# Attention in a token, attention and feed-forward tower: the last value products move from step 1 to step 2, and the maxima's products of five steps are dealt anew

## The edit

The sixth value block of a sequence moves from step 1 to step 2 of the next one, on TensorE and (its copy) on ScalarE. Place 1 of a step now lies between the two halves of its value block, and place 2 behind the second. The counts of steps 6, 14, 18, 19, 21 and 22 change; in step 6 the order of the products stays as it was, since its two products stood behind both halves before. Of all steps with values only step 14 has a product in place 1. The sum of the products stays at 48.

```diff
-LAST_VALUES_AT = 1
+LAST_VALUES_AT = 2
 MAX_AT = [(1, 0, 0, 0, 1), (1, 0, 0, 2, 0), (0, 0, 0, 0, 0), (1, 0, 0, 0, 1),
-          (1, 0, 0, 0, 0), (1, 0, 0, 0, 0), (2, 2, 0, 0, 0), (1, 0, 0, 0, 0),
+          (1, 0, 0, 0, 0), (1, 0, 0, 0, 0), (2, 0, 2, 0, 0), (1, 0, 0, 0, 0),
           (1, 0, 0, 1, 1), (1, 0, 0, 0, 0), (2, 0, 0, 1, 1), (1, 0, 0, 1, 1),
-          (1, 0, 0, 0, 0), (2, 0, 0, 0, 1), (1, 0, 2, 0, 0), (1, 0, 0, 0, 0),
-          (1, 0, 0, 2, 0), (2, 0, 0, 0, 0), (1, 0, 2, 0, 0), (0, 0, 0, 1, 1),
-          (0, 0, 0, 0, 1), (1, 0, 0, 0, 0), (1, 0, 1, 0, 0), (1, 0, 0, 0, 0)]
+          (1, 0, 0, 0, 0), (2, 0, 0, 0, 1), (1, 1, 1, 0, 0), (1, 0, 0, 0, 0),
+          (1, 0, 0, 2, 0), (2, 0, 0, 0, 0), (1, 0, 1, 0, 0), (1, 0, 0, 2, 1),
+          (0, 0, 0, 0, 1), (0, 0, 0, 0, 1), (1, 0, 0, 0, 0), (1, 0, 0, 0, 0)]
...
                     for i in range(2):
                         if s in VALUES_AT and main:
                             values(b, par, VALUES_AT.index(s), i)
                         if s == LAST_VALUES_AT and not first:
                             values(b - 1, 1 - par, 5, i)
-                    for place in (1, 2):
-                        max_products(place)
+                        max_products(1 + i)
```

## The computation

```python
def _L0_attn_ref(x, w_qkv, w_out):     # x: 16 sequences, 512 tokens, 192 wide; 12 heads of 16
    scale = W ** (-0.5)
    q, k, v = jnp.split(x @ w_qkv, 3, axis=2)          # v is not used
    attn_score = jnp.einsum('binh,bjnh->bijn', q, k) * scale
    attn_weight = jax.nn.softmax(attn_score, axis=2)
    out = jnp.einsum('bijn,bjnh->binh', attn_weight, k)
    return out.reshape(B, S, W) @ w_out

h = _L0_tok_ref(x, ...)
h = h + _L0_attn_ref(_layernorm(h), w_qkv, w_out)
h = h + _L0_ffn_ref(_layernorm(h), ...)
```

## The kernel as it stood

| | us |
|---|---|
| median of three runs | 1220.61 |
| the profiled execution, its own time | 1217.68 |
| its span in the trace | 1216.0 |
| TensorE busy, whole span | 1114.4 (92%) |
| VectorE busy | 856.9 (70%) |
| ScalarE busy | 722.6 (59%) |
| from 400 to 800 us: TensorE / VectorE / ScalarE busy | 393.73 / 312.67 / 277.01 |
| one maximum on VectorE (line 963), mean, x768 | 0.687 |
| one exponential on ScalarE (line 867), mean, x384 | 1.022 |
| h0 tiles of two successive sequences start at | 533.60 and 582.60 |

### Its profile

The page is one execution under the profiler, slowest core; times in us unless marked ns, Lnnn a source line. Parts: engine busy times, 40 slices in busy tenths (PEclk is TensorE's granted clock), DMA queues, the critical chain, the costliest instruction groups (busy, mean ns, idle before and its releaser), DMA issues.

```text
span 1216.0 us, 21451 instructions
## 1 busy us (share of the span) xinstructions
PE 1114.4 (92%) x6372; PEld 658.9 (54%) x6372; DVE 856.9 (70%) x1984; ACT 722.6 (59%) x991; POOL 429.2 (35%) x455
## 2 busy tenths in 40 slices
PE   1987479999999999999999999999998779999998
PEld 0875324344444444444444444544433469999998
DVE  4877578787777877877778778777773275555662
ACT  0663214666766766676667667666667555555552
POOL 7763460230212202202123022121201177777773
PEclk9999667999999999999999999999999989999999
DMA  6226381224133152251342424413302212222211
GB/s 191 79 61 207 97 174 55 91 80 131 62 97 121 63 130 93 80 139 52 104 115 67 130 84 85 133 50 106 106 27 85 77 45 86 89 81 78 78 52 40
DMA packets 95424, 113.12 MB, mean 93 GB/s; under 512 B 14289, under 2 KB 82608, under 8 KB 95376
## 3 DMA queue, kind: packets, MB, share of 16 engines
q1 hardware_dynamic: 91408, 103.08, 29.8%
q0 software_dynamic: 3968, 9.44, 2.8%
HBM read 66.07 MB, written 44.04 MB: 91 GB/s over the span
## 4 chain that ended last, share of the span: by engine, by line
PE 74%; DVE 10%; POOL 6%; issue 5%; ACT 4%; DMA 1%; ACTq 0%; SPq 0%; DVEq 0%
PE ps L1117 15%; PE ps L1086 12%; PE ps L1104 9%; PE ps L1429 8%; PE ps L1439 6%; DVE mx L963 5%; PE ps L1070 5%; POOL tok L301 5%; PE ps L1138 4%; PE ps L1050 3%; PE ps L1441 3%; PE ps L1125 2%; ACT wide L867 1%; PE ps L639 1%; PE ps L1061 1%
## 5 line engine op out<-in xcount | busy, mean ns | idle before, releaser
L963 DVE TENSOR_REDUCE mx<-ps 128x1 f32<-128x512 f32 x768 | 503.0, 687 | 146.5 <-PE ps L1086 141.9
L867 ACT ACTIVATE wide<-ps 128x1024 f32<-128x1024 f32 x384 | 381.4, 1022 | 57.1 <-PE ps L1104 55.6
L1117 PE MATMUL ps<-wide,kaug 128*32 128x512 f32 x1536 | 184.7, 598 | 1.1 <-ACT wide L867 1.1
L1086 PE MATMUL ps<-k_even,q_even 96*128 96x512 bf16 x384 | 144.4, 402 | 5.6 <-DVE mx L963 4.4
L1086 PE MATMUL ps<-wide 96*128 96x512 bf16 x384 | 137.5, 383 | 4.6 <-DVE mx L963 2.6
L767 POOL TENSOR_TENSOR rstd<-ve,half 128x2 f32<-128x2 f32 x32 | 23.8, 745 | 323.9 <-DVE ve L943 323.9
L775 POOL TENSOR_TENSOR rest<-x,part 128x512 f32<-128x512 f32 x48 | 55.6, 1158 | 229.7 <-ACT part L842 229.7
L1359 ACT ACTIVATE wide<-ps,b 128x512 f32<-128x512 f32 x96 | 66.8, 696 | 99.1 <-PE ps L1429 99.1
L1328 POOL TENSOR_TENSOR act_lo<-wide,act_hi 128x512 fp32r<-128x512 f32 x96 | 121.8, 1301 | 4.2 <-ACT act_hi L1362 4.2
L1429 PE MATMUL ps<-zc,w0c 128*128 128x512 f32 x480 | 120.7, 404 | 2.2 <-DVE zc L653 2.2
L1104 PE MATMUL ps<-wide 98*128 98x512 bf16 x384 | 113.8, 379 | 3.1 <-ACT wide L867 3.1
(11 more groups left out here) (149 smaller groups left out, 1608.8 us busy)
## 6 DMA issues: line engine op xcount, KB each, us to landing
parts_d<-part SPq DMA_DIRECT2D x48, 384.0 KB, 2.6
wide<-parts_d SPq DMA_DIRECT2D x288, 64.0 KB, 2.6
q_even<-parts_d SPq DMA_DIRECT2D x144, 64.0 KB, 2.9
k_even<-parts_d SPq DMA_DIRECT2D x144, 64.0 KB, 3.0
h_d<-h SPq DMA_DIRECT2D x16, 384.0 KB, 2.8
y_d<-z_or_y SPq DMA_DIRECT2D x16, 384.0 KB, 2.7
lnxb<-lnx_d SPq DMA_DIRECT2D x15, 383.2 KB, 4.1
lnx_d<-wide POOLq DMA_DIRECT2D x8, 384.0 KB, 11.3
```

The costliest lines, as they stand in the source:

```text
L867: act.activation(E[:, u % 2, s % 4, :, :], ps[:, 2 * (s % 2):2 * (s % 2) + 2, :], ACT.Exp, scale=SCALE).then_inc(a_exp, 1)
L963: dve.tensor_reduce(mx[:, k % NT, k // NT:k // NT + 1], ps[:, 4 + k % 2, :], AX_X, ALU.max, negate=True).then_inc(v_mx, 1)
L1086: pe.matmul(ps[:, 4 + k % 2, :], qs[par][0:ST, h, t * P:(t + 1) * P], ks[par][0:ST, h, :], start=True, stop=True).then_inc(t_mx, 1)
L1117: last = pe.matmul(ps[32 * j:32 * j + 32, 6, :], kaug[par][:, t, 4 * (u // 2) + j, :], E[:, u % 2, j, i, :], start=(t == 0), stop=(t == NT ...
```

## Timing with the edit

Change in run time: +0.15%.

The changed kernel takes 1222.18 us (median of 20 runs, 1221.06 to 1223.76) against 1220.74 us before (20 runs, 1219.23 to 1221.71): a ratio of 1.0015, 95% interval 1.0008 to 1.0021. By the medians it is slower by 1.4 us (1.0 to 2.6 us by the interval of the ratio), where 1218.0 was forecast.

The account below looks back on a forecast made before the run. TensorE was taken to bound the stage (busy 393.73 of 400 us). Gains of 0.29 and 0.05 less 0.05, 0.14 and 0.05 left 0.10 us per sequence, 0.25 at best; 0.18 x 14 = 2.5 us, giving 1218.0 us, range 1214.0 to 1222.0.

Parts of the forecast that it names:

- The gain: Steps 1 to 5: values moved to step 2 fill TensorE's 0.29 us stand; 0.05 lost, perhaps 0.05 gained from VectorE.
- waiting for the copy of h: Step 2: TensorE stands 0.29 us before the key transpose; with the values put there, this gap goes.
- lost cover: Step 1: without the values before them, the second h0 tiles may wait for the first copy, at most 0.05 us.
- VectorE's earlier norm: Steps 3 to 5: VectorE gets its second norm over a microsecond earlier, which may free another 0.05 us.
- The parting: Step 14: a product between the value blocks pays the values' start once more, 0.10 to 0.18 us, 0.14 in the sum.
- the way out: Step 14: at the first value block's end, perhaps as much again as the 0.09 us start of values.
- Step 19: Four products there; at 687 ns per maximum VectorE just keeps up, and 0.05 us was allowed.
- multiplied by fourteen: Whole attention loop: 0.18 us saved per sequence, times some fourteen that carry a later one's front work, 2.5 us.
- The way to the other side: Slower, 1223.4 us, if parted values cost about 0.3 us per handover and step 19's products waited 0.2; slower had chance 0.15.

## Afterwards

### Why the prediction was wrong

The main cause of the outcome: the value block that moved to step 2 gave 0.36 us in each of thirteen loop sequences, as foreseen, and the product that was put between the two halves of a value block in step 14 took 0.25 us back in sequences 1 to 14, with 0.09 us more in step 19, where a product waits for VectorE. Sequences 0 and 14 then lost 1.1 us between them. With the move alone the kernel took 1215.5 us; the changed kernel with step 14 put together again took 1218.1; the changed kernel took 1222.2; the new deal of the products without the move took 1226.2; the kernel before took 1220.8 beside them.

- **The gain was right.** The forecast was 0.29 us of waiting for the copy of h, some 0.05 of lost cover and 0.05 from VectorE's earlier norm: 0.29 net. The trace shows 0.36, of which 0.28 is there by the scores of step 3. The lost cover in step 1 cost nearly nothing in the loop: the tiles started 0.05 us behind the copy, and 0.23 us behind the product before them.
- **The parting was mis-sized, and this is the step that failed.** Putting a product between the two halves of step 14's value block was put at 0.10 to 0.18 us, 0.14 in the sum, and measured 0.24 to 0.25. The forecast took one handover from product to values, 0.09, and left the way out as a perhaps. Both ends cost: 0.10 for the way in (0.32 us from the product to the second half, against 0.22 between products), and some 0.13 for the way out and the new start, as two halves hold the engine for 1.00 and 0.99 us and one block for 1.86. In single records the four value products that go side by side start as a group every 0.43 us within a block, but 0.54 us pass from the last group to the next product. The Trainium skill says on the page TensorEngine Tiling (Array Packing), section Tiling Modes, that changing the tiling mode drains the engine; values use 128 x 32 tiles (a quarter of the array's columns each) and the products the full width, and the trace agrees, with some 0.1 us at each change. The values also work in f32 and the products in bf16, but that alone doesn't show in the spacing: the full-width f32 h0 tiles start 0.23 us behind such a product. No run separates a drain from other costs of the change of tiles.
- **Step 19 was mis-sized too.** 0.05 us was allowed for the four products there; the wait for VectorE is 0.09. With these two terms as measured 0.02 to 0.04 us is left of a loop sequence's gain, where the forecast reckoned with 0.18; over thirteen sequences that is 1.9 us of the miss.
- **The sum was multiplied by fourteen as if every sequence were alike.** The gain exists in thirteen. Sequence 0 has no earlier values to move, and is 0.30 us longer by the new deal. In sequence 14, which has no h0 tiles, taking the values out of step 1 left products for maxima with nothing between them, and steps 0 to 5 grew by 0.49 us (0.83 for the whole sequence); with the values in step 1 for that sequence they took their old time again. That term was missing from the sum; the two sequences make 1.3 us of the miss. It was the cover that the forecast priced at 0.05 us for the loop, where the h0 tiles still stand.
- **The way to the other side had been named** (a whole drain at each handover and four products that wait), with about 0.3 us for a handover, 0.2 for the products and 1223.4 us in all. No run shows a handover of 0.3: the whole parting cost 0.25, and the products waited 0.09. The direction was the one that came to pass, by the same two terms; that 1223.4 lies near the measured 1222.2 is in part luck, since both were over-sized and the losses of sequences 0 and 14 were left out.

By the traces attention is 0.65 us longer (13 x -0.037 + 0.30 + 0.83, without the first step, in which the clock rose at another moment), and the runs show 1.0 to 2.6 us more (1.4 by the medians). The rest isn't settled. The profiled execution of the changed kernel spent 2.7 us more than that of the kernel before after its last scores, with TensorE's granted clock at 0.80 and not 0.90 from 953 to 970 us. But the trace of the kernel before is of an unusually short execution: it took 1217.68 us, where no other run of that kernel was under 1218.95. From the last score product to the end of the span all six traces stand in two groups, 263.7 and 264.0 us (the kernel before and the move alone) and 266.2 to 266.6 us (the four kernels with the new deal). Taken alone that could be an effect of the deal; the medians speak against it, since the new deal without the move and the changed kernel with step 14 put together again came out at +5.4 and -2.7 us, where the sums of attention give +5.3 and -2.4 and leave no room for another 2.5. That the whole outcome lay in the clock there is ruled out: with the last values moved and nothing else the kernel is 5.3 us faster.

### What to carry to other kernels

A stage that is bound by TensorE has its gaps to win, and a wait for another engine is filled by moving a block that already exists, without cutting it. Putting a full-width product inside a block of products on 32-column tiles costs the change of tiles twice more (0.25 us here), and is worth it only if it ends a longer wait at that place; here none stood there, the two products behind the block took their plain 0.44 us. Before multiplying a saving by the number of iterations, go through the first and the last ones, where the work that covered the moved block may be missing.

### What the runs showed of the hardware that was not expected

Between attention and feed-forward the same eight output products took 1.57 us in one execution and 2.93 in the other. TensorE, kernel before and kernel after:

```profile
960.50 1.57 PE L1138 MATMUL ps<-wout_s,aT 96*128 96x192 f32 x8 [0.67 <-ACT aT L878]
```

```profile
961.97 2.93 PE L1138 MATMUL ps<-wout_s,aT 96*128 96x192 f32 x8 [0.67 <-ACT aT L878]
```

TensorE had stood for 0.67 to 1.11 us before each of the five groups from 953 us up to these products, in both kernels. The granted clock was 1.00 from 940 to 960 us in both; from 960 to 970 it was 0.83 on the mean before and 0.66 after, between the two levels 1.2 and 2.4 GHz. In the kernel before it was 1.00 up to 966.6 us and 0.50 from 967 to 970, in the changed kernel 0.50 from 960.4 to 966.6. So the lower clock met this chain of dependent work in the changed kernel, and came behind it in the kernel before, for work of the same order: from the four transposes of o (956.44 and 957.50 us) to the first product of feed-forward (966.80 and 970.44) it took 10.36 us before and 12.94 after, which is 2.6 of the 2.7 us. Why the clock fell earlier, no run shows. The Trainium skill, TensorE: Matmul & The Clock Gate, Part 1, has idling TensorE fall to half its clock; the trace agrees with the level, though here TensorE was not idle throughout but worked in short groups, busy for 6.4 and 6.6 of the 10 us from 950 to 960.
